# A graph layer's count tiles turned by DMA transposes instead of TensorE, with one key comparison a sub-step

**Profiler page.** How to read it: one execution, slowest core, us unless ns; L and a number is a source line. 1 busy time by engine, 2 the same in 40 slices (tenths; PEclk the granted TensorE clock), 3 DMA queues, 4 the chain that set the end, 5 groups by cost and what they waited for, 6 DMA issues and landing times. The chain is left out here.

```text
span 559.4 us, 13930 instructions
## 1 busy us (share of the span) xinstructions
PE 506.7 (91%) x5902; PEld 440.5 (79%) x5902; DVE 466.5 (83%) x925; ACT 226.2 (40%) x510; POOL 26.8 (5%) x35
## 2 busy tenths in 40 slices
PE   3338999899899999999999999999889999999992
PEld 2128987778788788788878887758689999999992
DVE  5879779989888798889888888778598989999953
ACT  1345865655565555555555555414690000000000
POOL 1500000000000000000000000012100101010100
PEclk9657999999999999999999999999989999999997
DMA  9301111122211111122111111102746393939301
GB/s 184 85 18 57 59 58 57 59 87 72 69 60 58 58 57 58 58 85 87 58 57 58 58 59 57 58 1 61 165 115 169 84 213 80 226 89 223 80 1 27
DMA packets 29148, 45.63 MB, mean 82 GB/s; under 512 B 2567, under 2 KB 25455, under 8 KB 29080
## 3 DMA queue, kind: packets, MB, share of 16 engines
q1 hardware_dynamic: 28290, 43.21, 30.1%
q10 hardware_dynamic: 310, 0.83, 0.4%
q0 software_dynamic: 480, 0.64, 0.4%
HBM read 23.12 MB, written 21.54 MB: 80 GB/s over the span
## 5 line engine op out<-in xcount | busy, mean ns | idle before, releaser
L629 ACT ACTIVATE AT<-bank 125x625 bf16<-125x625 f32 x125 | 89.4, 715 | 133.2 <-PE bank L1398 132.6
L1543 PEld LDWEIGHTS bank<-H,AT 125*125 125x125 f32 x1250 | 140.1, 189 | 0.5
L1543 PE MATMUL bank<-H,AT 125*125 125x129 f32 x1250 | 140.1, 275 | 0.0
L1415 PE MATMUL bank<-AT,parts 125*128 125x125 bf16 x1875 | 125.2, 219 | 0.0
L1415 PEld LDWEIGHTS bank<-AT,parts 125*128 125x128 bf16 x1875 | 110.4, 98 | 0.0
L1078 DVE SCALAR_TENSOR_TENSOR AT<-sums_out,p_big,AR 125x625 f32<-125x625 f32 x125 | 102.1, 868 | 8.9 <-PE bank L1543 7.5
L890 DVE TENSOR_TENSOR window_space<-iota_b,window_space 128x1280 bf16<-128x1280 bf16 x125 | 102.3, 818 | 4.9 <-PE bank L1398 4.6
L890 DVE TENSOR_TENSOR window_space<-iota_c,window_space 128x1280 bf16<-128x1280 bf16 x125 | 102.3, 818 | 0.0
L1398 PEld LDWEIGHTS bank<-window_space 128*128 128x128 bf16 x1250 | 70.4, 99 | 36.0 <-issue 17.5
L1398 PE MATMUL bank<-window_space 128*128 128x125 bf16 x1250 | 81.9, 212 | 13.7 <-DVE window_space L890 10.3
L1428 PE MATMUL bank<-AR,parts 125*128 125x500 bf16 (+1 forms) x273 | 64.0, 351 | 0.0
(11 more groups left out here) (155 smaller groups left out, 343.2 us busy)
## 6 DMA issues: line engine op xcount, KB each, us to landing
counts_t<-AT SPq DMA_DIRECT2D x25, 683.6 KB
AR<-counts_t SPq DMA_DIRECT2D x25, 683.6 KB
counts_t<-AT SPq DMA_DIRECT2D x25, 79.3 KB
AR<-counts_t SPq DMA_DIRECT2D x25, 79.3 KB
X<-in_x_dram SPq DMA_DIRECT2D x1, 1400.0 KB
out_dram<-S SPq DMA_DIRECT2D x5, 280.0 KB
S<-in_src_dram ACTq DMA_DIRECT2D x1, 360.9 KB
S<-in_dst_dram SPq DMA_DIRECT2D x1, 360.9 KB
```

Source lines behind the costliest of these rows:

```text
L629: act.activation(AT_b[t % 4][:, :, g * w:(g + 1) * w].rearrange("p h (w l) -> p h w l", l=WN), slots(BP, P).rearrange("p w (l h) -> p h w ...
L1415: ins = M.matmul(AI[:, 0:P], X3[:, h, j, :], AT_b[t % 4][:, h, :], start=(h == 0 and j == 0), stop=(h == T - 1 and j == 2))
L1543: ins = M.matmul(bank[g % 4][0:P, i * FS5:i * FS5 + D + 1], Vs[n % SLOTS][:, i, :], H[:, h, :], start=False, stop=(h == T - 1 and i in (2, ...
```

**Old kernel.**

- median of 3 runs: 561.45 us (561.36 to 565.62)
- the profiled execution: 561.35 us, span 559.4 us
- TensorE matmul busy: 506.7 us, 91% of the span
- TensorE weight loads busy: 440.5 us, 79%
- VectorE busy: 466.5 us, 83%
- ScalarE busy: 226.2 us, 40%
- DMA traffic: 45.63 MB, mean 82 GB/s

**Task.**

```python
# layer 0
x_in  = segment_sum(x[src], dst) / max(deg_in, 1)  @ W_in.T
x_out = segment_sum(x[dst], src) / max(deg_out, 1) @ W_out.T
y = layernorm(x + 0.5 * x_in + 0.5 * x_out + x @ W_root.T)
# layer 1, self loops added to src and dst
h = y @ W
e = leaky_relu((h @ att_src)[src] + (h @ att_dst)[dst], 0.2)
w = exp(e - segment_max(e, dst)[dst])
alpha = w / segment_sum(w, dst)[dst]
out = layernorm(y + segment_sum(h[src] * alpha[:, None], dst))
```

**Patch.**

- The transposes on TensorE and the evictions of their results are gone. The synchronizing engine (SyncE) stores a finished tile, waits until the store has landed and the transpose of the tile before it is done, and issues a DMA transpose from the stored tile into one of ten buffers for transposed tiles (before: eight).
- The stored tile is padded to 128 x 3,200 elements; the padding columns are cleared once by GpSimd.
- ScalarE adds the in-degrees by a copy of the transposed block onto itself, two tiles behind the building of the counts (`LAG`). The outgoing sums, the reciprocals and the projected means move one tile later.
- Row keys and column keys lie side by side, so that one comparison of 2,560 elements takes the place of two of 1,280.
- Layer 1 loads its chunks from the padded tiles, each by one DMA instead of two.

The diff, cut to its core:

```diff
+    LAG, TURNED = 2, 10
     SUM_GROUPS = [(0, 2), (2, 5), (5, 9), (9, 13), (13, 17), (17, 21), (21, 25)]
     SUMS_AT = {}
     for _k, (_lo, _hi) in enumerate(SUM_GROUPS[:-1]):
         for _i in range(NC * (_hi - _lo)):
-            SUMS_AT.setdefault((_hi + 1 + _i // NC, (0, 0, 1, 1, 2, 3, 4)[_i % NC]), []).append(
+            SUMS_AT.setdefault((_hi + LAG + _i // NC, (0, 0, 1, 1, 2, 3, 4)[_i % NC]), []).append(
                 (_k, _i // (_hi - _lo), _lo + _i % (_hi - _lo)))
     LAST_SUMS = len(SUM_GROUPS) - 1
     ROOT_AT = {(0, 1): 0, (0, 3): 1, (1, 1): 2, (1, 3): 3, (2, 1): 4, (2, 3): 5}
-    RECIPROCAL_AT = {4: (0, 4), 8: (4, 8), 12: (8, 12), 16: (12, 16), 20: (16, 20), 24: (20, 24), 25: (24, 25)}
-    MEANS_AT = {t: [t - 5] for t in range(5, 25)}
-    MEANS_AT[25] = [20, 21, 22, 23]
+    RECIPROCAL_AT = {5: (0, 4), 9: (4, 8), 13: (8, 12), 17: (12, 16), 21: (16, 20), 25: (20, 24), 26: (24, 25)}
+    MEANS_AT = {t: [t - 6] for t in range(6, 26)}
+    MEANS_AT[26] = [20, 21, 22, 23]
...
-    counts_t = nc.dram_tensor("counts_t", [T, P, N], bf16, kind="Internal").ap()
+    counts_t = nc.dram_tensor("counts_t", [T, 128, T * 128], bf16, kind="Internal").ap()
...
-        NA = -(-N // 64) * 64
-        AT_all = [sb(f"AT{b}", [P, NA]) for b in range(2)]
-        AT = [a[:, 0:N].rearrange("p (t d) -> p t d", t=T) for a in AT_all]
-        AR_all = [sb(f"AR{b}", [P, NA]) for b in range(2)]
-        AR = [a[:, 0:N] for a in AR_all]
-        S_all = [sb(f"S{b}", [P, NA]) for b in range(2)]
-        S = [a[:, 0:N] for a in S_all]
+        NA = T * 128
+        AT_all = [sb(f"AT{b}", [128, NA]) for b in range(2)]
+        AT = [a[0:P, 0:N].rearrange("p (t d) -> p t d", t=T) for a in AT_all]
...
-        row_key, col_key = [window_space[:, i * KEYS:(i + 1) * KEYS].rearrange("p (w h) -> p w h", h=HALVES)
-                            for i in range(2)]
-        row_hot, col_hot = [window_space[:, 2 * KEYS + i * HOTS:2 * KEYS + (i + 1) * HOTS]
-                            .rearrange("p (q w k h) -> p q w k h", q=2, w=GW, k=128) for i in range(2)]
+        all_keys = window_space[:, 0:2 * KEYS].rearrange("p (n i w h) -> p n i w h", n=NG * T, i=2, w=GW)
+        all_hots = window_space[:, 2 * KEYS:2 * KEYS + 2 * HOTS].rearrange("p (q i w k h) -> p q i w k h", q=2, i=2, w=GW, k=128)
+        row_hot, col_hot = all_hots[:, :, 0], all_hots[:, :, 1]
...
+        AT_b = [AT_all[i // 2][:, :].bitcast(bf16)[:, i % 2 * NA:(i % 2 + 1) * NA] for i in range(4)]
+        AR_b = [(AR_all + S_all + [X_all])[i // 2][:, :].bitcast(bf16)[:, i % 2 * NA:(i % 2 + 1) * NA] for i in range(TURNED)]
+        at, ar = [[a.rearrange("p (h d) -> p h d", h=T) for a in b] for b in (AT_b, AR_b)]
...
             def fast():
+                sp.wait_ge(s_atpad, 4)
                 for t in range(T):
                     sp.wait_ge(s_at, NG * (t + 1))
-                    by_rows(sp, counts_t[t:t + 1, :, :].rearrange("a p n -> p (a n)"),
-                            AT_b[t % 4].rearrange("p h d -> p (h d)"), s_store[t % 4])
-                for i in range(4):
-                    sp.wait_ge(s_store[i], 32 * len(range(i, T, 4)))
+                    sp.dma_start(counts_t[t], AT_b[t % 4]).then_inc(s_store[t % 4], 16)
+                    sp.wait_ge(s_store[t % 4], 16 * (t // 4 + 1))
+                    if t:
+                        sp.wait_ge(s_turned, 16 * t)
+                    if t >= TURNED:
+                        sp.wait_ge(s_out, NC * (group_of(t - TURNED) + 1))
+                    sp.dma_start_transpose(ar[t % TURNED], counts_t[t]).then_inc(s_turned, 16)
...
-                    by_rows(sp, chunk[n % RING].rearrange("p i h d -> p i (h d)"),
-                            counts_t[5 * g:5 * g + 5, :, c * 625:(c + 1) * 625].rearrange("i p x -> p i x"),
-                            s_load[n % RING])
+                    sp.dma_start(chunk[n % RING].rearrange("p i h d -> p i (h d)"),
+                                 counts_t[5 * g:5 * g + 5, :, c * 640:(c + 1) * 640].rearrange("i p x -> p i x")
+                                 ).then_inc(s_load[n % RING], 16)
...
+                for i in range(4):
+                    pool.memset(at[i][:, :, P:128], 0.0).then_inc(s_atpad, 1)
...
-                for i, keys in enumerate((row_key, col_key)):
-                    act.activation(keys[:, g * P:(g + 1) * P, :], KT[g][:, i * 256:(i + 1) * 256]
-                                   .rearrange("p (h w) -> p w h", h=HALVES)[:, 0:P, :], ACT.Copy).then_inc(s_wks, 1)
+                for i, (scale, first) in enumerate(((1.0, 0.0), (128.0, MID))):
+                    act.activation(all_keys[:, g * T:(g + 1) * T, i, :, :], KT[g][:, i * 256:(i + 1) * 256]
+                                   .rearrange("p (h w) -> p w h", h=HALVES)[:, 0:P, :].rearrange("p (n w) h -> p n w h", w=GW),
+                                   ACT.Copy, scale=scale, bias=first).then_inc(s_wks, 1)
...
-                        act.wait_ge(s_store[t % 4], 32 * (t // 4))
+                        act.wait_ge(s_store[t % 4], 16 * (t // 4))
...
-                def ar_evict(t, g):
-                    if g == 0 and t >= 8:
-                        act.wait_ge(s_out, NC * (group_of(t - 8) + 1))
-                    act.wait_ge(s_tp, NG * t + g + 1)
-                    act.activation(AR_b[t % 8][:, g * 625:(g + 1) * 625].rearrange("p (k j) -> p k j", k=5), slots_b(TP),
-                                   ACT.Copy, accum_out=deg_part[:, t * NG + g:t * NG + g + 1]).then_inc(s_ar, 1)
-
-                for t in range(T + 1):
+                    act.activation(at[t % 4][:, :, g * w:(g + 1) * w].rearrange("p h (w l) -> p h w l", l=WN),
+                                   slots(BP, 128).rearrange("p w (l h) -> p h w l", h=T), ACT.Copy).then_inc(s_at, 1)
+
+                def add_degrees_in(t, g):
+                    if g == 0:
+                        act.wait_ge(s_turned, 16 * (t + 1))
+                    a = ar[t % TURNED][0:P, 5 * g:5 * g + 5, 0:P]
+                    act.activation(a, a, ACT.Copy, accum_out=deg_part[:, t * NG + g:t * NG + g + 1]).then_inc(s_ar, 1)
+
+                for t in range(T + LAG):
                     for g in range(NG):
                         if t < T:
                             at_evict(t, g)
...
                                 root_h(j - 1)
                             if j < T // 5:
                                 root_x(j)
-                        if t:
-                            ar_evict(t - 1, g)
-                    if t:
+                        if t >= LAG:
+                            add_degrees_in(t - LAG, g)
+                    if 1 <= t <= T:
...
-                    for keys, hot, io in ((row_key, row_hot, iota_b), (col_key, col_hot, iota_c)):
-                        full = [128, GW, 128, HALVES]
-                        ins = V.tensor_tensor(
-                            hot[:, n % 2, :, :, :], io[:, :, :].rearrange("p (a k) h -> p a k h", a=1).broadcast_to(full),
-                            keys[:, cols(n, GW), :].rearrange("p (w a) h -> p w a h", a=1).broadcast_to(full), ALU.is_equal)
-                    ins.then_inc(s_hot, 1)
+                    full = [128, 2 * GW, 128, HALVES]
+                    V.tensor_tensor(all_hots[:, n % 2].rearrange("p i w k h -> p (i w) k h"),
+                                    iota_b[:, :, :].rearrange("p (a k) h -> p a k h", a=1).broadcast_to(full),
+                                    all_keys[:, n].rearrange("p i (w a) h -> p (i w) a h", a=1).broadcast_to(full),
+                                    ALU.is_equal).then_inc(s_hot, 1)
...
-                        ins = V.tensor_tensor(deg_sum16[:, h, :], deg_sum16[:, h, :], AT_b[t % 4][:, h, :], ALU.add)
+                        ins = V.tensor_tensor(deg_sum16[:, h, :], deg_sum16[:, h, :], at[t % 4][0:P, h, 0:P], ALU.add)
...
-                def turn(t, g):
+                def sum_in(t, g):
                     if g == 0:
                         pe.wait_ge(s_at, NG * (t + 1))
-                    ge(pe, s_ar, NG * t + g)
-                    for i in range(5):
-                        ins = M.transpose(slots_b(TP)[:, i, :], AT_b[t % 4][:, 5 * g + i, :], ident_b[:, :])
-                    ins.then_inc(s_tp, 1)
-
-                def sum_in(t, g):
-                    if g == 0:
                         ge(pe, s_agin, t)
                     for h in range(5 * g, 5 * g + 5):
                         for j in range(3):
-                            ins = M.matmul(AI[:, 0:P], X3[:, h, j, :], AT_b[t % 4][:, h, :],
+                            ins = M.matmul(AI[:, 0:P], X3[:, h, j, :], at[t % 4][0:P, h, 0:P],
...
-                        ins = M.matmul(OP[m % 2][:, 0:w], X3[:, t, j, :], AR_b[t % 8][:, c0:c0 + w],
+                        ins = M.matmul(OP[m % 2][:, 0:w], X3[:, t, j, :], ar[t % TURNED][0:P, 4 * c:4 * c + w // P, 0:P],
...
-                        if t:
+                        if 1 <= t <= T:
                             if (t, g) == (1, 0):
```

(62 more changed lines are left out.)

**Effect.** The kernel now needs 4.5% less time.

The changed kernel takes 537.12 us (median of 4 runs, 535.66 to 539.32) against 561.4 us before; the ratio is 0.9548, with a 95% interval of 0.9504 to 0.9593. The profiled execution took 539.32 us, span 537.5 us, so its trace is some 2 us longer than the median run.

What follows compares the result with a forecast made beforehand. TensorE was taken to set the pace where the counts are built: 561.4 us less 34 us for removed transposes plus 4 us at the end, about 531 us, with 8 in 10 between 518 and 572 us.

Steps and rivals of the forecast that it cites:

- 4 us given back at the end: After the last product: the last tile's store, transpose and degree additions, only partly covered by remaining sums, cost 4 us.
- 39 us before waits: Count-building stage, TensorE: removing five transposes, 0.31 us a sub-step, over 125 sub-steps is worth 39 us.
- a few more waits for VectorE: 34 us won: Count-building stage: TensorE keeps the pace at about 2.2 us a sub-step, with a few more VectorE waits; 34 us won.
- VectorE by its busy time, 42.74 of 50 us: Count-building stage: VectorE, busy 2.14 us a sub-step, would be nearly as tight as TensorE after the removal.
- The fixed part of a comparison: VectorE's key comparisons: merging two into one drops one fixed part, at most 0.16 us.
- The way to end slower: Store and transpose in series delay ScalarE's evictions: 14.5 us a tile, 50 us lost, about 611 us; slower by over 1% 0.28.
- The guess for the transpose, 5.3 us: DMA queues: a padded tile of 0.82 MB is transposed at half the store's rate, taking 5.3 us.

**Why the prediction was right, and where it was off.**

The forecast was 531 us, between 518 and 572: 34 us won on TensorE and 4 us given back at the end, so 30 us less. Measured were 537.12 us, 24.3 us less than before.

**The main cause was the one forecast.** TensorE set the pace of the stage that builds the counts, and the change takes five transposes a sub-step off it. With these transposes issued again in the changed kernel, their results read by nobody and the DMA transposes still running, the time went from 537.12 back to 560.58 us, a ratio to before of 0.9946 instead of 0.9548. So their own time on TensorE is worth 22 to 23 us of the gain, where the prediction had 39 us before waits. The merged comparison alone, on the kernel before, gave 560.19 us, a ratio of 0.9942: worth some 3 us, it is not the main cause.

**The step that was mis-sized: "a few more waits for VectorE: 34 us won".** The transposes cost 0.31 us a sub-step, 39 us over 125 sub-steps, and 5 us were allowed for waits; a sub-step was to take about 2.2 us. It took 2.30 us in the steady part, where four tiles (20 sub-steps) went from 50.5 to 46.0 us. The whole stage became 27.4 us shorter, from 310.1 to 282.7 us, and that includes sums which only moved out of it.

What was missed is first of all where VectorE waits. In its program order it adds a finished chunk of outgoing sums, or a projected mean, ahead of the next one-hot block; it waits there for TensorE, and TensorE then waits for the one-hot block. With these additions one sub-step later and no work taken away, the kernel took 526.79 us, a gain of 6.1% over before instead of 4.5%, and four tiles took 44.1 us, 2.2 us a sub-step as forecast. Less work for VectorE alone (the additions of the out-degrees cut down) gave only 533.66 us, because the time came back as waits for sums (8.3 instead of 3.7 us in four tiles). With both, four tiles took 43.5 us and the kernel 519.04 us: once the order is mended, the same cut in work is worth almost 8 us. TensorE's own time for four tiles, added up from the distances of its starts, is about 43.1 us: 20 sub-steps of 0.48 (product) and 0.84 (incoming sums), 24 wide chunk steps of 0.63, four narrow ones of 0.17 and four means of 0.22, where a chunk step is the three matmuls of one chunk of outgoing sums. So the waits in VectorE's order, and after them its amount of work, account for the shortfall.

The prediction weighed VectorE by its busy time, 42.74 of 50 us, as if the rest were room. The profile before shows that it was not. VectorE was busy 85.5 of 100 us there, and of the 14.5 us left it waited 12.3 us for sums and 1.9 us for means, both TensorE's results (busy us, mean ns, then idle time before them and what ended it, 200 to 300 us):

```profile
L924 DVE TENSOR_TENSOR sums_out<-sums_out,bank 128x500 f32<-128x500 f32 (+1 forms) x14 | 8.7, 618 | 12.4 <-PE bank L1428 12.3
```

**The fixed part of a comparison was read too large.** From mean durations (a comparison of 1,280 elements in 818 ns, an addition of 625 in 479 ns, so two different operations) the prediction took up to 0.16 us that a merged comparison saves. But successive VectorE instructions overlap at their ends: in the changed kernel the next one starts 1.40 us after a comparison that is recorded as 1.48 us long, and in the kernel before 80 comparisons of 818 ns kept VectorE busy for 61.11 us, not 65.4. Split into two again, the comparison cost the changed kernel 4 us (541.35 us), 0.03 us a sub-step. For TensorE the prediction had read starts, for VectorE durations; the first was right. The Trainium skill's page "VectorE: DVE Perf Modes", section "Rules for kernel authors", advises to minimize the number of operations. The direction agrees with this case, but one operation less a sub-step saved only these 0.03 us.

**The end: 4 us given back was right by size, but by luck, since its reason was another.** The prediction had the last tile's store, transpose and degree additions come late. From the last product to the first projection of outgoing sums the changed kernel took 3.3 us longer (20.2 instead of 16.9 us), but TensorE was busy in this stretch for 19.95 of 20.6 us: it did sums that the later schedule had moved there. That schedule puts the outgoing sums one tile later, so seven more chunk steps lie behind the last product, 4.4 us at 0.63 us each (two took 1.26 us from start to start), and the 30 transposes that lay there before, 1.8 us, are gone from it. ScalarE waited 0.57 us for the last transpose; all idle time of TensorE in this stretch comes to 0.65 us.

**The way to end slower did not come.** By it the store and the transpose of a tile would take 14.5 us and hold up ScalarE, 611 us in all. They land in 3.4 and 5.5 us (medians), and the queue that issues them waited 4.5 us a tile for the next tile. The guess for the transpose, 5.3 us, was close by luck: it took half the rate of the plain transfers, with the time to landing left out. Inside one transpose (320.4 to 322.4 us) the DMA engines moved 289 GB/s, inside one store (313.6 to 315.1 us) 410 GB/s, so about 0.7 of the rate; at 289 GB/s the tile's 0.82 MB take 2.8 us of the 5.5. The Trainium skill's page "Advanced Engine Details and Errata", section "X-Bar Transpose (TRN2)", says that transposing DMAs are as fast as regular ones. Here the transpose was somewhat slower: 800 KB landed in 5.5 us, a plain load of as much from the same tensor in layer 1 in 4.8 us (median) and a store in 3.4 us; that difference did not matter, since it was off the path.

**What to carry to other kernels.**

When work leaves the engine that sets the pace, look at what the next engine waits for in its own program order, not only at its busy share: an instruction that waits for the first engine's newest result, placed ahead of what that engine needs next, ties the two together, and moving it back one step was worth 9 to 10 us here, where cutting a seventh of that engine's work was worth 3 to 5 us without the move and almost 8 us after it. An engine's idle time is room only if it isn't spent waiting for the engine that is to become faster. Take an engine's cost from the distances of its starts, on every engine alike, since recorded durations overlap. The transfer that replaced an engine's work cost nothing that showed here: its chain of some 9 us fitted into a tile's 11.5 us, and the lag that makes room for it was paid once, at the end (3.3 us). What happens when the chain does not fit was not tried.

**What the runs showed of the hardware that was not expected.**

A DMA transpose of 800 KB from DRAM landed 5.5 us after its issue (149 GB/s), and it occupied the issuing queue for about 3.3 us, where a store's issue took 0.34 us (line, operation, count, duration min/median/max in ns, first and last start; then the us to landing, min/median/max):

```profile
L448 SPq DMA_TRANSPOSE AR<-counts_t x12: 3126/3309/4094, 53.8 to 318.0; - x12
...
DMA to landing us min/median/max: 5.2/5.5/6.9
```

It moves small packets: those under 512 bytes went from 2,567 to 82,717 in the run. With DMA at 0.54 of its time and 143 GB/s in the stage (0.21 and 64 GB/s before), the durations on the engines stayed within about 1%: TensorE's matmuls for the incoming sums took 218 ns where they had taken 219, and VectorE's degree additions 484 ns where they had taken 479.
